# Low halves of the attention probabilities: VectorE makes the last two score pieces of a head, GpSimd the first four

### Which function is being tuned?

```python
def _L0_attn_ref(tokens, norm_w, Wq, Wkv, Wout, Wg):
    x = rmsnorm(tokens, norm_w)
    q = x @ Wq
    kv = x @ Wkv
    k, v = jnp.split(kv, 2, axis=-1)
    q, k, v = map(split_heads, (q, k, v))
    sim = jnp.einsum('bhid,bhjd->bhij', q, k) * SCALE
    causal_mask = jnp.triu(jnp.ones((n, n), dtype=bool), k=1)
    sim = jnp.where(causal_mask, -jnp.finfo(sim.dtype).max, sim)
    attn = jax.nn.softmax(sim, axis=-1)
    out = jnp.einsum('bhij,bhjd->bhid', attn, v)
    ...
    return out @ Wout

h = _L0_tok_ref(x, L0_tok_W, L0_tok_gamma)
h = jnp.concatenate([h, txt], axis=1)
h = h + _L0_attn_ref(_layernorm(h, axis=-1), ...)
h = h + _L0_ffn_ref(_layernorm(h, axis=-1), ...)      # 8 experts, top-192 tokens each
```

### What was edited?

In each of the 64 heads, GpSimd makes `p_lo` of pieces 0 to 3 and VectorE that of pieces 4 and 5 (512 and 128 columns), by the same subtraction. The one semaphore `p_lo_done` becomes `p_lo_pool` and `p_lo_dve`, and the waits of TensorE and ScalarE on it are rewritten for the two. In VectorE's order the two subtractions of the first head of a pair stand after the last `add_out` and the router copies, before `values_lo(n, "d")`; those of the second head stand after the last `project_lo`.

```diff
+        LOW_POOL = 4
...
                         pool.wait_ge(st_free, e + 1)
                         pool.tensor_tensor(p_lo[:, hd, at:at + w], p32[:, e % RING32, 0:w],
-                                           p_hi[:, hd, at:at + w], ALU.subtract).then_inc(p_lo_done, 1)
+                                           p_hi[:, hd, at:at + w], ALU.subtract).then_inc(p_lo_pool, 1)
...
                         for hd in range(2):
-                            for i in range(NPIECE):
+                            for i in range(LOW_POOL):
                                 low_part(n, hd, i)
...
-                            pe.wait_ge(p_lo_done, 12 * n + 6 * hd + 3)
+                            pe.wait_ge(p_lo_pool, LOW_POOL * (2 * n + hd) + 3)
                         if tiles[-1] >= TH:
-                            pe.wait_ge(p_lo_done, 12 * n + 6 * hd + 6)
+                            pe.wait_ge(p_lo_pool, LOW_POOL * (2 * n + hd + 1))
+                            pe.wait_ge(p_lo_dve, (NPIECE - LOW_POOL) * (2 * n + hd + 1))
...
                         if e >= RING32:
-                            act.wait_ge(p_lo_done, e - RING32 + 1)
+
+                            k, j = (e - RING32) // NPIECE, (e - RING32) % NPIECE
+                            if j < LOW_POOL:
+                                act.wait_ge(p_lo_pool, LOW_POOL * k + j + 1)
+                            else:
+                                act.wait_ge(p_lo_dve, (NPIECE - LOW_POOL) * k + j - LOW_POOL + 1)
...
+                    def low_part(n, hd, i):
+                        e = 12 * n + 6 * hd + i
+                        w = sum(q[2] for q in SCORE_PIECES[i])
+                        at = PIECE_START[i]
+                        dve.wait_ge(st_free, e + 1)
+                        dve.tensor_tensor(p_lo[:, hd, at:at + w], p32[:, e % RING32, 0:w],
+                                          p_hi[:, hd, at:at + w], ALU.subtract).then_inc(p_lo_dve, 1)
...
                         if r3 is not None:
                             copy_logits(r3, 1)
                             copy_x2(r3, 2)
+                        for i in range(LOW_POOL, NPIECE):
+                            low_part(n, 0, i)
                         values_lo(n, "d")
...
                         if ahead:
                             project_lo(n + 2, 2)
                             project_lo(n + 2, 3)
+                        for i in range(LOW_POOL, NPIECE):
+                            low_part(n, 1, i)
                         if r1 is not None:
                             x2_variance(r1)
```

More of the change, by code:

```diff
@@ L146, in fusion_block_kernel @@
         st_free = sem("st_free")
-        p_lo_done = sem("p_lo_done")
+        p_lo_pool = sem("p_lo_pool")
+        p_lo_dve = sem("p_lo_dve")
         pv_done = sem("pv_done")
```

### Where does the old version spend its time?

One profiled execution on the slowest core, in us unless ns is written; L12 is line 12 of the kernel. 1 busy time (PEld: TensorE's weight loads), 2 busy tenths in 40 slices (PEclk: granted clock), 3 DMA queues, 4 the chain that ended last, 5 costly groups with the idle time before them and its releaser, 6 DMA issues.

```text
span 1242.5 us, 28028 instructions
## 1 busy us (share of the span) xinstructions
PE 1060.3 (85%) x10648; PEld 916.1 (74%) x10648; DVE 777.4 (63%) x1919; ACT 662.8 (53%) x1572; POOL 611.9 (49%) x659
## 2 busy tenths in 40 slices
PE   0478998899998899999899999995305999999996
PEld 0356887788787788788678878774205999999996
DVE  1546669667857766867866686664582555555551
ACT  0246665666655667656466656662203556566551
POOL 4127655666644557555466655562213354444432
PEclk9979999999999999999999999999556999999998
DMA  7223321223431114331131232110204434444422
GB/s 165 56 65 67 74 56 40 59 63 60 104 88 39 41 40 87 82 88 40 41 74 44 54 90 65 41 40 27 97 2 122 92 78 86 114 110 114 115 31 26
DMA packets 71964, 86.16 MB, mean 69 GB/s; under 512 B 16870, under 2 KB 67126, under 8 KB 71846
## 3 DMA queue, kind: packets, MB, share of 16 engines
q1 hardware_dynamic: 53040, 64.01, 20.1%
q0 software_dynamic: 10576, 17.13, 7.6%
q10 hardware_dynamic: 8230, 3.42, 1.7%
HBM read 33.89 MB, written 12.73 MB: 38 GB/s over the span
## 4 chain that ended last, share of the span: by engine, by line
PE 70%; DVE 19%; DMA 4%; issue 3%; ACT 2%; SPq 1%; POOL 0%; POOLq 0%; ACTq 0%; DVEq 0%
PE pj_b L527 19%; PE y_b L1613 11%; PE h_b L1613 11%; DVE mx L1052 4%; PE mx_b L557 4%; PE st_b L579 4%; PE st_b L581 4%; PE o_b L605 3%; PE o_b L609 3%; PE o_b L607 3%; DMA img<-in_x 2%; PE tr_b L620 1%; PE st_b L584 1%; PE pj_b L648 1%; DVE top_i L1793 1%
## 5 line engine op out<-in xcount | busy, mean ns | idle before, releaser
L503 POOL TENSOR_TENSOR p_lo<-p,p_hi 128x512 f16<-128x512 f32 (+1 forms) x384 | 394.7, 1040 | 327.7 <-ACT p_hi L890 324.5
L889 ACT ACTIVATE p<-st_b 128x512 f32<-128x512 f32 (+1 forms) x384 | 207.8, 541 | 143.0 <-issue 86.8
L1052 DVE TENSOR_REDUCE mx<-mx_b 128x1 f32<-128x512 f32 (+3 forms) x512 | 236.7, 500 | 49.5 <-PE mx_b L561 32.4
L890 ACT ACTIVATE p_hi<-st_b 128x512 f16<-128x512 f32 (+1 forms) x384 | 208.1, 542 | 0.0
L581 PE MATMUL st_b<-query_max,key_max 65*128 65x512 f16 (+3 forms) x512 | 154.8, 308 | 0.0
L579 PE MATMUL st_b<-query_both,key_both 128*128 128x512 f16 (+3 forms) x512 | 148.4, 309 | 4.0 <-DMA query_max<-m_row 2.8
L557 PE MATMUL mx_b<-key_both,query_both 128*128 128x512 f16 (+3 forms) x512 | 137.8, 313 | 16.2 <-DVE mx L1052 9.9
L605 PE MATMUL o_b<-v_hi,p_hi 128*128 128x65 f16 x1344 | 140.0, 195 | 3.2 <-DVE heads_out L1074 1.5
L605 PEld LDWEIGHTS o_b<-v_hi,p_hi 128*128 128x128 f16 x1344 | 123.7, 98 | 21.4 <-issue 6.5
L607 PE MATMUL o_b<-v_lo,p_hi 128*128 128x64 f16 x1344 | 139.4, 193 | 0.0
L609 PE MATMUL o_b<-v_hi,p_lo 128*128 128x65 f16 x1344 | 139.4, 194 | 0.0
(11 more groups left out here) (168 smaller groups left out, 2790.8 us busy)
## 6 DMA issues: line engine op xcount, KB each, us to landing
w_raw<-in_L_ffn_w SPq DMA_DIRECT2D x16, 1024.0 KB, 6.6
query_both<-cut_q_hi SPq DMA_DIRECT2D x128, 96.0 KB, 2.2
query_max<-cut_q_lo SPq DMA_DIRECT2D x64, 96.0 KB, 2.2
key_both<-cut_k_hi SPq DMA_DIRECT2D x64, 96.0 KB, 2.2
key_both<-cut_k_lo SPq DMA_DIRECT2D x64, 96.0 KB, 2.2
key_max<-cut_k_hi SPq DMA_DIRECT2D x64, 96.0 KB, 2.2
ffn_rows<-xn SPq DMA_DIRECT2D x4, 768.0 KB, 4.1
out<-h_even SPq DMA_DIRECT2D x2, 768.0 KB, 3.9
```

The source lines that it names most:

```text
L503: pool.tensor_tensor(p_lo[:, hd, at:at + w], p32[:, e % RING32, 0:w], p_hi[:, hd, at:at + w], ALU.subtract).then_inc(p_lo_done, 1)
L889: act.activation(p32[:, e % RING32, 0:w], st_b[:, i % 2, 0:w], ACT.Exp, scale=SCALE)
L890: act.activation(p_hi[:, hd, at:at + w], st_b[:, i % 2, 0:w], ACT.Exp, scale=SCALE).then_inc(st_free, 1)
L1052: r = dve.tensor_reduce(mx[:, hd, col:col + 1], mx_b[:, i % 2, at:at + w], AX.X, ALU.max)
```

### What were the times without the change?

| | |
|---|---|
| Time, median of 3 runs | 1244.61 us (1242.6 to 1245.92) |
| Profiled execution, own time | 1244.25 us |
| Profiled execution, span | 1242.5 us |
| PE busy | 1060.3 us (85%) |
| DVE busy | 777.4 us (63%) |
| ACT busy | 662.8 us (53%) |
| POOL busy | 611.9 us (49%) |
| Mean granted TensorE clock | 0.952 |

### Did it help?

The kernel now needs 0.59% more time.

The changed kernel takes 1252.23 us (median of 4 runs, 1252.16 to 1254.37), beside 1244.32 us of the kernel before (now the median of 4 runs): 1.0059 times as long, with a 95% interval of 1.0034 to 1.0083. It is slower by 7 us by this ratio, by 8 us by the medians.

What follows compares the result with a forecast made beforehand. TensorE was taken to bound the attention. VectorE's added work on the chain, +6 us, less 4 us from small operations held less by GpSimd, gave +2 us: 1246.6 us, range 1238 to 1256.

Steps and rivals of the forecast that it cites:

- its largest term: VectorE's two added operations delaying its own next work in the nine or so pairs with root steps: +6 us.
- what bounds the kernel: In the attention, TensorE bounds: busy 97.2 of 103 us in an ordinary stretch, 93.3 of 100 with norm and router work.
- GpSimd's relief buys nothing: Taking 101 us over 64 heads off GpSimd buys nothing directly, since TensorE hardly ever waits for a low half.
- the price of the two operations: VectorE's two added operations take at most 0.69 + 0.29 = 0.98 us per head, 63 us in all.
- no new wait of TensorE or ScalarE on the low halves: No new wait should end last: in VectorE's order both subtractions precede reductions that TensorE's later pieces need anyway.
- the cost on the chain: In nine or so pairs with root steps, VectorE's delayed work costs 18 us if all counts; a third taken, +6 us.
- the 0.98 us put down for a head: VectorE's two operations per head, 0.69 + 0.29 us at most, used for the cost in pairs with root steps.
- the relief of 4 us: Small VectorE operations, maxima joins and root steps, held less while GpSimd runs: 5 us back, perhaps 4 on the chain.

### Why was the prediction right in its range and wrong in its steps?

The prediction was 1246.6 us, with a range of 1238 to 1256; the time was 1252.23. It gave most weight (0.46) to a difference within 0.3%; the kernel became slower by 0.59%, to which it gave 0.30. That the time lies in the range is in part luck: the range was 18 us wide, its largest term had the wrong places, and a cause of loss was not in the sum.

"Pair n" is here the time from TensorE's transpose of the first head's row maxima of pair n (0 to 31) to that of pair n+1, taken from the profiled executions.

**The main cause.** VectorE gets its two subtractions also in the four heads (the second of pairs 0, 4, 12 and 20) where it has no idle time up to a result that TensorE waits for. With VectorE making the low halves in only those four heads the kernel took 1252.73 us beside 1244.48 (ratio 1.0057); with VectorE making them in the other sixty it took 1245.57 (1.0013, interval from 1.0000). In the other heads they fall into idle time of VectorE, or nearly so; in these four they lengthen TensorE's wait by 0.5 to 1.3 us.

**Right: what bounds the kernel, and that GpSimd's relief buys nothing.** GpSimd lost 100.7 us of work, and none of the 31 pairs' stretches became shorter by more than 0.3 us at the same clock.

**Right: the price of the two operations.** By the nearest shapes it was put at 0.69 + 0.29 us per head; they took 686 + 285 ns. VectorE's busy time grew by 48.0 us and not by 62, since the records of neighbouring operations overlap.

**Right: no new wait of TensorE or ScalarE on the low halves.** In the attention TensorE waited for a low half once before (1.5 us) and ScalarE twice (1.3 us together); after the change neither did. The waits that cost are those for the row maxima and for the copy of the router's probabilities (`pT`), which were there before.

**Wrong in place, near in size: the cost on the chain.** The prediction took the nine pairs in which VectorE takes square roots by steps, both heads, at a third of 18 us, +6 us. Of these eighteen heads only three cost anything, the second ones of pairs 4, 12 and 20, where the stretch became longer by 1.00 to 1.49 us at full clock, more than the 0.98 us put down for a head (the subtractions move what follows by 0.8 us; 0.2 us in each is a second wait, and 0.5 us in pair 5 is a small operation that is held); in the other fifteen the work is free, or nearly so. The fourth costly place, the second head of pair 0, is outside the nine. It costs where VectorE was already what TensorE waited for, and the waits of the kernel before said where that is: 2.95 us in pair 1, 1.23 in pair 5, 1.92 in pairs 13 and 21, each ended by VectorE. The longer waits alone are worth 3.6 us, measured with matmuls without use in TensorE's waits, which keep both kernels at full clock in those pairs: 0.04, 1.49, 1.03 and 1.00 us.

**Wrong: the relief of 4 us.** Small operations of VectorE were to be held less often once GpSimd does less. That they are held is right: the join of the maxima took 0.15 us when GpSimd was idle at its start and 0.47 us on average when it was at work. But the number of meetings did not fall. Of the 64 joins 29 started while GpSimd worked before the change and 31 after; of the 54 root steps on six columns at lines 1115, 1117 and 1119 of the kernel before it was 22 both times. The join took 298 ns on average beside 294, and these root steps 21.5 us in the attention beside 19.6. One meeting was even new where it counts: ahead of TensorE's wait in pair 5 an operation of VectorE of 0.17 us now starts while GpSimd works and takes 0.66 us, and with the two subtractions this makes the 1.3 us by which the wait grew.

**Missing: TensorE's clock.** Nothing in the prediction spoke of it, so the sum had it at nothing. In the profiled execution of the changed kernel the clock fell to half, 1.2 GHz, in short stretches of pairs 1, 5, 6, 13, 14, 21 and 22 (in 21 at no cost, as it fell into waits); in that of the kernel before in 11, 13 and 22. Against the lengths at full clock that is 9.3 us of loss beside 3.9. With matmuls without use put into TensorE's waits in pairs 1 and 5 and at the end of pairs 12 and 20, the clock stayed full in pairs 1, 5, 13 and 21, and each kernel became faster by 3 to 4 us: the changed one took 1248.30 us, the one before 1241.89 beside 1245.34 without them. So the clock does cost time here. The Trainium skill, "TensorE: Matmul & The Clock Gate", Part 1, states that activity releases the throttle; the filled waits agree with that. It states too that the number of slow matmuls at the start of one kernel differs from run to run. The traces show such a difference in the middle as well, between two kernels with the same matmuls: in pair 1 the clock stayed full behind a wait of 2.95 us in the kernel before, and halved about one of 2.94 us in the kernel in which VectorE makes the low halves of the other sixty heads.

**What stays open.** How much of the 7 to 8 us is clock. The two profiles suggest 3.6 us of waits, 0.4 us of small differences elsewhere and 5.3 us of clock, less 1.3 us made up before and behind the attention. But each is one execution. That of the kernel before had a high mean granted clock, 0.952, where 35 later executions of it lie between 0.939 and 0.952 with a mean of 0.945; so the two profiles may set the clock's share too high, though this mean counts halved clock outside of the attention too. Outside of the 31 pairs the profiled executions of the eight kernels differ by up to 9 us (483.0 to 492.5). The one with sixty heads on VectorE lost 8 us to halved clock in the attention and still took 1242.91 us, the least of its ten times, because what lies before and behind was 6.5 us shorter than in the profile of the kernel before. And filling the waits, which took the halved clock out of pairs 1, 5, 13 and 21, left the two kernels 6.4 us apart by the medians, more than the 4 us of waits and small differences; clock in other pairs may make up the rest, which is not shown. Filling the remaining waits, where the part of PSUM that the fillers write is in use by other engines, was not tried. That the four heads are the cause is shown; how the loss divides between wait and clock is not settled.

### What carries over to other kernels?

Before work is moved to an engine that is a third idle, list the waits that this engine ends on the busiest one, and see what stands in its order ahead of each. In this kernel the moved work was free, or nearly so, everywhere else; of the four places with such a wait it cost 1.0 to 1.5 us for 0.9 us of work in three and next to nothing in one, before any loss of clock. So move it in all places but those: with four heads of 64 left as they were, almost the whole loss was gone. A longer wait of TensorE may also be paid for in its clock, so a comparison of two traces has to be made at equal clock, stretch by stretch, before a difference is put down to the order of work.

### What was unexpected about the hardware?

- Waits of TensorE of only 1.9 to 3.5 us had the clock at half (1.2 GHz) during or behind them, in some executions and not in others. It added up to 2.9 us to a pair of heads that takes 22.4 us at full clock. Pairs 6 and 14 had it from 0.1 to 1.1 us behind two waits of 1.17 and 0.61 us that follow each other closely; the kernel before has the same two waits there and kept the full clock.
- The same instructions at the same clock take the same time to about 0.02 us over stretches of 20 to 30 us, from kernel to kernel (pairs 2, 3, 4, 7, 8 and 12, for example). So what differs by more in such a stretch is worth looking up in the trace.
- Three subtractions of VectorE with both inputs in SBUF, 496 columns in all, took 1.88 us together while GpSimd cut weights in SBUF; two of 512 and 128 columns took 0.88 us while GpSimd was idle.
- Small operations of VectorE whose inputs all lie in SBUF were held when they started while GpSimd worked: the join of the maxima took 0.15 us otherwise and 0.47 us on average then, up to 1.15; the root steps on six columns 0.16 and 0.66 us, up to 1.02. One of the same size with an input in PSUM (`den<-o_b,gate`) took 0.16 us either way.
